# The last norm of a mixture-of-experts block without its mean, in a kernel of one core: centred expert weights, squares on ScalarE, y rows loaded in groups

### Which function is being tuned?

```python
h = _layernorm(x, axis=-1) * (1 + cb) + sb
logits = h @ Wg + bg
w = jax.nn.softmax(logits, axis=-1)
top_w, top_idx = jax.lax.top_k(w, K)                      # K = 2
top_w = top_w / (top_w.sum(axis=-1, keepdims=True) + EPS_GATE)
for e in range(num_experts):
    g = jax.nn.gelu(h @ W1[e] + b1[e], approximate=False)
    y = g @ W2[e] + b2[e]
    out = out + cw[:, e:e + 1] * y                        # cw: top_w in its expert's column, else 0
mu = out.mean(axis=-1, keepdims=True)
var = out.var(axis=-1, keepdims=True)
out = (out - mu) / jnp.sqrt(var + EPS_LN) * gamma + beta
return x + gb * out
```

### What was edited?

Four things. The rows of W2 and b2 are made to have mean 0 over the 128 outputs, on VectorE, ahead of the expert loop; every y row then has mean 0 and the last norm takes none off. The two rows of a token are combined as y1 + r y2, where r is the ratio of the two weights, so that the common factor drops out in the norm; the epsilon is scaled in its place (`eps_of`). ScalarE sums the squares of the combined rows with `accum_out` and takes the root, and VectorE multiplies by its reciprocal and by gamma in one instruction. The y rows are loaded in four groups (step 0, step 1, steps 2 and 3, steps 4 to 7), half of each by SyncE's queue and half by ScalarE's, and the stores of the last step are halved in the same way.

```diff
--- before.py
+++ after.py
@@ -190,10 +190,11 @@
             return ws(base - n, n)
 
         lgx = at(U * (E + 1))
-        zs, tws, tw1, tw2 = (at(U) for _ in range(4))
+        zs, tws, eps_of, squares_of = (at(U) for _ in range(4))
         tot8, nbk, endb, step_rows = (at(E) for _ in range(4))
         cmp32 = at(E * 32)
         ones_r = at(E)
+        w2_sums, b2_sums = at(E * FC), at(E)
         ebc, ebr = at(NB * E), at(NB * E)
         ebf, rbf, ebi, rbi = (at(NB) for _ in range(4))
         xg, ye = [at(RW) for _ in range(4)], [at(P) for _ in range(4)]
@@ -206,8 +207,7 @@
         idy = [at(1) for _ in range(4)]
         qk_flat = qk[:, :, :, :].rearrange("p n k w -> p (n k w)")
         wtab = qk_flat[:, 0:E * EW]
-        stb += [at(B * 6) for _ in range(4)]
-        lnb += [at(8 * B) for _ in range(4)]
+        stdC, rstdC = ([at(B) for _ in range(4)] for _ in range(2))
         GB = [at(P) for _ in range(2)]
         assert base <= WORK, base
         w2s = kv[:, 0:NT // 2].rearrange("p n b w -> p (n b w)")
...
@@ -276,6 +276,27 @@
 
 
         W_LOADS = 11
+
+        y_v = y_rows.rearrange("(b m i k) d -> b i m (k d)", b=B, i=C, k=2)
+        out_v = out.rearrange("b (n c i) d -> n b i c d", c=NC, i=C)
+        Y_GROUPS = ((0, 1), (1, 2), (2, 4), (4, NT))
+
+        def load_pairs(eng, half):
+
+            for m in range(4):
+                eng.wait_ge(S(f"y_stored{m}"), 16 * (NB // 4))
+            for g, (lo, hi) in enumerate(Y_GROUPS):
+                wait(eng, S(f"rows_in{g}"), 16 * (NB // 4))
+                for b in range(2 * half, 2 * half + 2):
+                    eng.dma_start(qk_flat[b * C:(b + 1) * C, lo * 2 * W:hi * 2 * W].rearrange("p (m w) -> p m w", w=2 * P),
+                                  y_v[b, :, lo * NC:hi * NC]).then_inc(S(f"rows_in{g}"), 16)
+
+        def store_out(eng, half, first, last):
+
+            for n in range(first, last):
+                eng.wait_ge(S("x3_ready"), n + 1)
+                for b in range(2 * half, 2 * half + 2):
+                    eng.dma_start(out_v[n, b], rows_of(xs[:, n], b)).then_inc(S("out_stored"), 16)
 
         @block.sync
         def _(sp):
@@ -334,19 +355,11 @@
                     load_rows(j * 4 + m, m)
 
 
-            for m in range(4):
-                sp.wait_ge(S(f"y_stored{m}"), 16 * (NB // 4))
-            y_v = y_rows.rearrange("(b n c i k) d -> n b i c (k d)", b=B, c=NC, i=C, k=2)
-            for n in range(NT):
-                m = n % 4
-                wait(sp, S(f"rows_in{m}"), 16 * (NB // 4 + B * (n // 4)))
-                for b in range(B):
-                    sp.dma_start(rows_of(qk_flat[:, n * 2 * W:(n + 1) * 2 * W], b), y_v[n, b]).then_inc(S(f"rows_in{m}"), 16)
-            out_v = out.rearrange("b (n c i) d -> n b i c d", c=NC, i=C)
-            for n in range(NT):
-                sp.wait_ge(S("x3_ready"), n + 1)
-                for b in range(B):
-                    sp.dma_start(out_v[n, b], rows_of(xs[:, n], b)).then_inc(S("out_stored"), 16)
+            load_pairs(sp, 0)
+            for n in range(NT - 1):
+                store_out(sp, 0, n, n + 1)
+                store_out(sp, 1, n, n + 1)
+            store_out(sp, 0, NT - 1, NT)
             sp.wait_ge(S("out_stored"), 16 * B * NT)
 
 
...
@@ -488,6 +501,7 @@
             nc.scalar.activation(lgx, lgx, ACT.Exp).then_inc(S("exp_ready"), 1)
             act.wait_ge(S("eb_ready"), 1)
             act.wait_ge(S("w1_in"), 16 * 3)
+            act.wait_ge(S("centred"), 1)
 
...
@@ -516,34 +530,27 @@
             gelu(NB - 1, 1)
 
 
-            def share(n, j, m):
-                act.wait_ge(S(f"rows_in{m}"), 16 * (NB // 4 + B) + 16 * B * j)
-                wait(act, S("x3_ready"), n - 3)
-                for b in range(B):
-                    last = nc.scalar.activation(ysum[m][:, b * P:(b + 1) * P], cols(qk_flat, (n * B + b) * 2 * P, P), ACT.Copy, scale=cols(tw1, n * B + b, 1))
-                last.then_inc(S("share_ready"), 1)
-
-            def deviation(n, m):
+            def squares(n):
+
+                act.wait_ge(S("pair_ready"), n + 1)
+                wait(act, S("square_ready"), n - 1)
+                for b in range(B):
+                    u = n * B + b
+                    last = nc.scalar.activation(ps[4 * (n % 2) + b][:, 0:P], ysum[n % 4][:, b * P:(b + 1) * P], ACT.Square, accum_out=squares_of[:, u:u + 1])
+                last.then_inc(S("square_ready"), 1)
+
+            def deviation(n):
+
                 act.wait_ge(S("varC"), n + 1)
-                ws4 = lnb[2 + m]
-                nc.scalar.activation(ws4[:, 5 * B:6 * B], ws4[:, 4 * B:5 * B], ACT.Sqrt).then_inc(S("stdC"), 1)
-
-            def scale_sums(n, m):
-
-                act.wait_ge(S("factors_ready"), n + 1)
-                ws4 = lnb[2 + m]
-                for b in range(B):
-                    last = nc.scalar.activation(ysum[m][:, b * P:(b + 1) * P], ysum[m][:, b * P:(b + 1) * P], ACT.Identity,
-                                                scale=ws4[:, 6 * B + b:6 * B + b + 1], bias=ws4[:, 3 * B + b:3 * B + b + 1])
-                last.then_inc(S("scaledC"), 1)
-
+                wait(act, S("rstdC"), n - 3)
+                nc.scalar.activation(stdC[n % 4], squares_of[:, n * B:(n + 1) * B], ACT.Sqrt).then_inc(S("stdC"), 1)
+
+            load_pairs(act, 1)
             for n in range(NT):
-                share(n, n // 4, n % 4)
-                if n >= 1: deviation(n - 1, (n - 1) % 4)
-                if n >= 2: scale_sums(n - 2, (n - 2) % 4)
-            deviation(NT - 1, 3)
-            scale_sums(NT - 2, 2)
-            scale_sums(NT - 1, 3)
+                squares(n)
+                if n >= 1: deviation(n - 1)
+            deviation(NT - 1)
+            store_out(act, 1, NT - 1, NT)
 
 
         @block.tensor
@@ -771,6 +778,8 @@
 
             def result(i, m, e):
                 pe.wait_ge(S("gelu_ready"), i + 1)
+                if isinstance(i, int):
+                    pe.wait_ge(S("centred"), 2)
                 wait(pe, S("y_ready"), i - 1)
                 for c in range(FC):
                     last = nc.tensor.matmul(ps[4 + m][:, 0:P], ge[m][:, c * P:(c + 1) * P], w2s[:, bass.ds(e * F + c * P, P)], start=(c == 0), stop=(c == FC - 1))
...
@@ -1197,8 +1206,18 @@
                 then(V.tensor_reduce(zs, lgx3[:, :, 0:E], AX, ALU.add))
                 then(V.tensor_scalar(zs, zs, EPS_GATE, 1.0, ALU.mult, ALU.add))
                 then(V.tensor_tensor(tws, zs, lgx3[:, :, E], ALU.add))
-                then(V.reciprocal(tw1, tws))
-                then(V.tensor_tensor(tw2, tw1, lgx3[:, :, E], ALU.mult))
+                then(V.scalar_tensor_tensor(out=eps_of, in0=tws, scalar=EPS_LN, in1=tws, op0=ALU.mult, op1=ALU.mult))
+
+            def centre(t, sums, k):
+
+                V.tensor_reduce(sums, t, AX, ALU.add).then_inc(S("row_sums"), 1)
+                dve.wait_ge(S("row_sums"), k + 1)
+                V.scalar_tensor_tensor(out=t, in0=sums.unsqueeze(2).to_broadcast(list(t.shape)), scalar=-1.0 / D, in1=t, op0=ALU.mult, op1=ALU.add).then_inc(S("centred"), 1)
+
+            dve.wait_ge(S("w1_in"), 16 * 3)
+            centre(wtab.rearrange("p (e w) -> p e w", e=E)[:, :, F + FC:EW], b2_sums, 0)
+            dve.wait_ge(S("w2_in"), 16)
+            centre(w2s.rearrange("p (r d) -> p r d", d=D), w2_sums, 1)
 
...
@@ -1244,46 +1263,45 @@
                 bias2(i, i % 4)
 
 
-            def sum_rows(n, m):
-                dve.wait_ge(S("share_ready"), n + 1)
-                for b in range(B):
-                    last = V.scalar_tensor_tensor(out=ysum[m][:, b * P:(b + 1) * P], in0=cols(qk_flat, (n * B + b) * 2 * P + P, P), scalar=cols(tw2, n * B + b, 1),
-                                                  in1=ysum[m][:, b * P:(b + 1) * P], op0=ALU.mult, op1=ALU.add)
-                last.then_inc(S("sum_ready"), 1)
-                dve.wait_ge(S("sum_ready"), n + 1)
-                wait(dve, S("scaledC"), n - 3)
-                statistics(n, 2 + m, "C", ysum[m], "factors_ready", 3)
-                dve.wait_ge(S("aggrC"), n + 1)
-                wait(dve, S("rstdC"), n - 3)
-                k = 2 + m
-                V.tensor_scalar(lnb[k][:, 4 * B:5 * B], lnb[k][:, 0:2 * B].rearrange("p (b s) -> p b s", s=2)[:, :, 1], EPS_LN, None,
-                                ALU.add).then_inc(S("varC"), 1)
-
-            def norm_factors(n, m):
+            def combine(n):
+
+                g = 0 if n < 1 else 1 if n < 2 else 2 if n < 4 else 3
+                dve.wait_ge(S(f"rows_in{g}"), 16 * (NB // 4 + B))
+                wait(dve, S("x3_ready"), n - 3)
+                y = ysum[n % 4]
+                for b in range(B):
+                    u = n * B + b
+                    last = V.scalar_tensor_tensor(out=y[:, b * P:(b + 1) * P], in0=qk_flat[:, u * 2 * P + P:(u + 1) * 2 * P], scalar=lgx3[:, u, E:E + 1],
+                                                  in1=qk_flat[:, u * 2 * P:u * 2 * P + P], op0=ALU.mult, op1=ALU.add)
```

(43 more changed lines are left out.)

### What does the profiler show before the change?

How to read it: one execution, slowest core, us unless ns; L and a number is a source line. 1 busy time by engine, 2 the same in 40 slices (tenths; PEclk the granted TensorE clock), 3 DMA queues, 4 the chain that set the end, 5 groups by cost and what they waited for, 6 DMA issues and landing times.

```text
span 517.4 us, 16620 instructions
## 1 busy us (share of the span) xinstructions
PE 322.4 (62%) x5629; PEld 255.6 (49%) x5630; DVE 359.0 (69%) x1207; ACT 248.8 (48%) x464; POOL 204.5 (40%) x191
## 2 busy tenths in 40 slices
PE   1599982137475674775752098888889989992000
PEld 1344431025354453554541088788788888882000
DVE  0776649256999998997987266666666666661996
ACT  1234456324555464455312245555556565561773
POOL 0022120011176686765766525545544443442000
PEclk9999995555665675555755589999999999997555
DMA  8799920220121235318201111212112211223943
GB/s 206 267 380 380 380 74 13 78 93 33 55 103 52 100 116 176 120 46 233 88 33 33 44 40 56 56 47 56 48 54 57 59 51 56 54 55 78 221 107 82
DMA packets 49938, 55.40 MB, mean 107 GB/s; under 512 B 9277, under 2 KB 32592, under 8 KB 49888
## 3 DMA queue, kind: packets, MB, share of 16 engines
q1 hardware_dynamic: 43920, 45.08, 29.1%
q0 software_dynamic: 4352, 8.47, 5.2%
q10 hardware_dynamic: 1616, 1.17, 0.8%
HBM read 25.50 MB, written 29.71 MB: 107 GB/s over the span
## 4 chain that ended last, share of the span: by engine, by line
PE 28%; DVE 26%; DMA 21%; issue 17%; SPq 3%; POOL 2%; ACT 2%; DVEq 1%; ACTq 0%; POOLq 0%
DMA work<-sorted_rows 12%; PE ps L769 7%; DMA work<-a_rows 7%; PE ps4x L579 3%; PE ps L761 2%; DVE work L1208 2%; PE ps4x L582 2%; DVE work L977 2%; DVE work L1016 2%; DVE work L1250 2%; PE ps L687 2%; PE ps L659 2%; PE ps L573 2%; PE ps L575 1%; PE ps4x L671 1%
## 5 line engine op out<-in xcount | busy, mean ns | idle before, releaser
L1380 POOL DMA_INDIRECT y_rows<-work x72 | 70.9, 985 | 97.1 <-DVE work L1223 91.8
L1336 POOL DMA_INDIRECT sorted_rows<-h2x,pos x64 | 72.5, 1133 | 28.5 <-issue 17.1
L769 PE MATMUL ps<-work,gz 128*128 128x128 f32 x576 | 80.5, 284 | 0.1
L776 PE MATMUL ps4x<-kv,work 128*128 x576 | 77.4, 277 | 0.9 <-ACT work L504 0.9
L504 ACT ACTIVATE work<-work 128x512 f32<-128x512 f32 x72 | 45.4, 630 | 67.0 <-DVE work L1218 43.6
L1218 DVE TENSOR_TENSOR work<-ps,gz 128x512 f32<-128x512 f32 x72 | 49.7, 690 | 38.6 <-PE ps L769 37.2
L769 PEld LDWEIGHTS ps<-work,gz 128*128 128x128 f32 x576 | 71.2, 195 | 2.2 <-issue 0.3
L776 PEld LDWEIGHTS ps4x<-kv,work 128*128 128x128 f32 x576 | 70.0, 192 | 1.5 <-issue 1.5
L499 ACT ACTIVATE gz<-qk 128x644 f32 x72 | 53.2, 740 | 13.9 <-issue 10.1
L977 DVE TENSOR_TENSOR_SCAN work<-work,diag 128x512 f32<-128x512 f32 x32 | 39.2, 1225 | 15.2 <-DMA work<-a_rows 15.2
L761 PE MATMUL ps<-ct,work 128*128 128x128 f32 x72 | 22.1, 307 | 34.3 <-DMA work<-sorted_rows 34.2
(11 more groups left out here) (199 smaller groups left out, 696.9 us busy)
## 6 DMA issues: line engine op xcount, KB each, us to landing
sorted_rows<-zero_rows SPq DMA_DIRECT2D x3, 5980.0 KB, 34.7
work<-a_rows SPq DMA_DIRECT2D x32, 256.0 KB
work<-sorted_rows SPq DMA_DIRECT2D x72, 65.0 KB, 1.8
qk<-y_rows SPq DMA_DIRECT2D x32, 128.0 KB, 4.5
xs<-in_x SPq DMA_DIRECT2D x32, 64.0 KB, 3.6
qk<-in_w SPq DMA_DIRECT2D x1, 2048.0 KB, 14.0
out_x<-xs SPq DMA_DIRECT2D x32, 64.0 KB, 1.8
y_rows<-work POOLq DMA_INDIRECT x72, 2.3
```

The costliest lines, as they stand in the source:

```text
L769: last = nc.tensor.matmul(ps[2 + m][:, c * P:(c + 1) * P], w1e[m4][:, c * P:(c + 1) * P], xTe[m], start=True, stop=True)
L776: last = nc.tensor.matmul(ps[4 + m][:, 0:P], ge[m][:, c * P:(c + 1) * P], w2s[:, bass.ds(e * F + c * P, P)], start=(c == 0), stop=(c == FC ...
L1336: nc.gpsimd.indirect_dma_start(sorted_rows, bass.IndirectOffsetOnAxis(ap=pos[q % 2][:, k * B + b:k * B + b + 1], axis=0), h2x[q % 2][:, b, ...
L1380: nc.gpsimd.indirect_dma_start(y_rows, bass.IndirectOffsetOnAxis(ap=idy[m].bitcast(I32), axis=0), ye[m], None, bounds_check=bound, oob_is_ ...
```

### What were the times without the change?

| | |
|---|---|
| time, median of 3 | 521.13 us |
| the profiled execution | 519.4 us, span 517.4 us |
| granted clock of TensorE, mean | 0.768 of full speed |
| DVE busy | 359.0 us (69%) |
| PE busy | 322.4 us (62%) |
| ACT busy | 248.8 us (48%) |
| chain that ended last | PE 28%, DVE 26%, DMA 21%, issue 17% |
| expert loop, first rows landed to last y rows stored | about 297 to 473 us |
| last stage, first y load to the end | about 473 to 517 us |

### Did it help?

New time over old: 0.9847, so faster.

The changed kernel takes 514.15 us (median of four, 512.13 to 515.1) against 521.34 us for the kernel before in the same comparison; the ratio is 0.9847, with a 95% interval of 0.9822 to 0.9873. The profiled execution took 515.1 us, its span is 513.1 us.

What follows compares the result with a forecast made beforehand. The prediction took VectorE to pace the last stage before, and the y loads at 223 GB/s to hold up the shortened steps after. 3.0 us won less 1.3 for centring gave 1.7 us, hence 519.3 us, range 516.8 to 521.8.

Steps and rivals of the forecast that it cites:

- 3.0 us won in the last stage: Last stage, first y load to last store: end at 510.9 against 513.13, plus 0.8 us from split stores, together 3.0 us.
- VectorE as the limit, 3.3 us a step: Last stage: without statistics, factors and wide gamma multiply, a VectorE step costs about 3.3 us; ScalarE's squares fit under that.
- The wait for the last group of loads (steps 4 to 7): Last stage: at 223 GB/s y loads end near 493.5; step 4 waits for its whole group, VectorE being ready at 491.
- What follows the fifth combination: Last stage from 493.5: four combinations, five variances, six residuals, 4.6 + 0.75 + 12 = 17.4 us, to 510.9.
- two saved issues, 0.8 us: End of last stage: splitting the last stores over two queues saves two issues of about 0.43 us, 0.8 us more.
- The centring, forecast to run 1.3 us over VectorE's idle time ahead of the expert loop: Behind the routing: centring takes some 11.3 us from 287.60 to 298.9, past the first copy at 297.54; loop starts 1.3 later.
- the one row it names, 0.74 us for 576: Before the expert loop: a VectorE reduction of 576 elements took 0.74 us, cited beside about 1.06 ns an element for centring.
- A function table that alternates on ScalarE between squares and roots, the way to 527 us: Last stage, rival: two 1.28 us table loads a step make ScalarE the limit at 4.8 us; chance of slower 0.17.
- The sum: Whole kernel: 3.0 us won in the last stage less 1.3 lost to centring is 1.7 us won.

### Why the direction was right and the size was not

The forecast was 519.3 us: 3.0 us won in the last stage, less 1.3 lost ahead of the expert loop. Measured were 514.15 us for 521.34, and a last stage 8.45 us shorter.

**The main cause of the outcome is VectorE's shorter step in the last stage.** The distance between two combinations (the instructions that add the two rows of each token) fell from 4.18 to 3.11 us. With the batch statistics alone put back on VectorE, in the place of ScalarE's squares, it was 4.41 us, the last stage went from 35.6 to 43.3 us, and the kernel took 522.13 us, 0.4% over the kernel before. So moving the statistics is worth 1.30 us a step, and the rest of what changed in the step costs 0.23. With the loads of the kernel before put back instead, the stage stayed at 35.7 us and the kernel at 514.75 us, with the same ratio to the kernel before as the whole change (0.9847). With the new loads alone in the kernel before, the time did not move (520.39 us, ratio 0.9998).

**VectorE as the limit, 3.3 us a step.** Right: it was 3.11 us. ScalarE's squares (0.26 to 0.28 us each, 0.19 us to read each sum, overlapping) took about 1.3 us of it and never held VectorE up.

**The wait for the last group of loads (steps 4 to 7): this step failed.** The prediction took the rate of the old loads, 223 GB/s, over to the new ones; 4.19 MB at that rate end 20 us into the stage, and the fifth combination would wait for them. They came at up to 346 GB/s, the flow fell off some 15 us into the stage, and the fifth combination began at 16.2 us without a wait, where 20.15 had been forecast. Of these 3.95 us, 2.5 are the wait that never came, and 1.45 come from VectorE's being ready sooner than the 17.65 us forecast. What follows the fifth combination took 16.57 us to the end of the last add where 17.4 had been forecast, 0.83 us, and the end 0.64 us less (below). These 5.4 us are what lies between the forecast of 3.0 us for the last stage and the 8.45 us measured. That 223 GB/s is no limit of SyncE's queue as such stood in the profile before: from 26 to 64 us it moved 380 GB/s there, from HBM to HBM, in packets of 2 KB where those of the y rows have 1 KB.

The reasoning that a late group stops VectorE was borne out where the rate was near the one it assumed: with both queues writing the same half of the partitions the loads made 225 GB/s, VectorE waited 3.77 us before the fifth combination, and the stage took 41.5 us, beside the 44.05 less 3.0 = 41.05 us of the forecast. That the two are so close is in part luck: the fifth combination began at 22.06 us and not at 20.15, and what follows it was 1.5 us shorter than forecast. With the groups on one queue the stage took 42.05 us.

Why the rate rose: the change gives partitions 0 to 63 to one queue and 64 to 127 to the other, so both halves are written at once. Exchanging two of the four loads between the queues, with nothing else touched, took the rate from 346 to 225 GB/s. On one queue, which goes through both halves in turn, the same groups made 201 GB/s. Of what was run, only two queues on different halves gave the high rate; one load over all partitions was not tried. The exchange also moves which part of `y_rows` in HBM is read at one time; no run tells that apart from the partitions. The Trainium skill, page "SBUF — State Buffer", section "Door 1: The DMA port swizzle", states that partitions 0 to 31 reach 8 of the 16 DMA ports of SBUF, that 0 to 63 reach the same 8, and 64 to 127 the other 8, with about 218 GB/s for 8 ports. The traces agree with that figure: windows of 4 us gave 197 to 237 GB/s for the groups on one queue, for the two queues on the same half and for the old loads on one queue (257 in the last window of the old loads, in which stores run beside them). The same page, under "Can I just issue two DMAs to hit both halves?", says no, with a gain of 6% measured. Here it was 54% (346 over 225, two queues on different halves over two on the same half), with loads of 256 and 512 KB on the queues of SyncE and ScalarE, and for this kernel the measurement decides.

**Where the 8.45 us lie.** The first combination starts 4.33 us after the first issue, where it was 5.78, as ScalarE no longer scales first: 1.45 us. From the first to the last combination it is 21.20 us for 26.32: 5.12 us, as five steps of 3.11 in the place of 4.18 give 5.3 and the waits for rows in the first two take 0.2 back. From the last combination to the end it is 10.07 us for 11.95: 1.88 us, of which the halved stores are 1.44 us (from the end of the last add 2.83 us for 4.27), where two saved issues, 0.8 us, had been forecast. No run puts these stores back alone, but the end took 2.8 to 3.0 us in all six profiles with them halved and 4.0 to 4.3 in the two without.

**The centring, forecast to run 1.3 us over VectorE's idle time ahead of the expert loop.** Right in the main at that place: 11.27 us of work for 11.3 forecast, and the first copy of turned rows starts 1.1 us later against the routing; without the centring that delay is gone. The forecast went by 1.06 ns an element, which the one row it names, 0.74 us for 576, doesn't give (1.28); the long instructions took 1.08, the short ones 1.2. The copy waits 0.46 us for the centring once its transposition is done, and the transposition itself comes 0.7 us later as the rows arrive later (see below). What the centring costs in the whole stays open. From the end of the routing to the first y load it is 185.75, 185.90 and 186.06 us in the three profiles without centring, and 186.12, 187.97, 188.13, 188.25 and 188.97 in the five with it: the latter are longer there by 0.1 to 3.2 us. The timed kernel without it (514.84 us, ratio 0.9860) was no faster than the one with it (0.9847).

**A function table that alternates on ScalarE between squares and roots, the way to 527 us.** It did not happen: one table load of 1.28 us stands in the whole last stage, before the first root.

**The sum.** 8.45 us in the place of 3.0, less the 1.3 for the centring, makes 7.15 us, and the medians differ by 7.2. That match is in part luck, as the 1.3 is the forecast and no measured term. The two profiled executions differ by only 4.3 us, which is 8.45 less 2.5 (188.25 less 185.75 from the end of the routing to the first y load) less 1.65: before the end of the routing, where no instruction is changed, the profile after is 1.65 us later. That point lay between 286.31 and 290.98 us in the eight profiles, and why is not known.

### What carries over to other kernels?

Before a grouped load is priced, look at which partitions are written at one time, not at the total rate of the old loads: here two queues on different halves of the partitions made 346 GB/s, two on the same half 225, and one that went through both in turn 201. A group is worth its wait only if it is whole before the engine that sets the pace needs its first step; with small loads in order the slower rate (237 GB/s) cost nothing here (35.7 us for the stage, and 35.6 with the grouped loads). In a stage where one engine is busy nearly all the time, the gain of moving work off it is about its duration times the steps (1.30 us a step here), and it shows best by putting that work back alone.

### What did the runs show of the hardware that was not expected?

One scatter by GpSimd took 1.52 us in the place of 0.96. It ran beside VectorE's 1,024-element centring instruction with two inputs in SBUF; those beside the reductions took 0.95 and 0.96 us, and in the kernel without the centring none at this place took longer. The Trainium skill, page "GPSIMD Engine Reference", section "8. Key points", states that GpSimd shares its SBUF interfaces with VectorE and meets contention from instructions with two SBUF inputs. The trace agrees; the last scatters came about 0.6 us later after the routing, and with them most of the 0.7 us by which the first rows of the expert loop were late.

The granted clock of TensorE rose later in most of the kernels with centring. Windows from the first transposition of the loop on, of the kernel before and of the kernel after (the clock is the third figure from the end):

```profile
299.05:301.05 2.00, 2.00 (x11) 2.00 (x11) 0.72 (x2) 0.00 (x0) 0.00 (x0) 0.50 0.12 33
301.05:303.05 2.00, 1.96 (x15) 1.61 (x14) 1.17 (x5) 1.85 (x3) 0.00 (x0) 0.95 0.00 0
```

```profile
303.43:305.43 2.00, 2.00 (x12) 2.00 (x11) 0.97 (x4) 1.37 (x2) 0.00 (x0) 0.50 0.00 0
305.43:307.43 2.00, 2.00 (x14) 2.00 (x14) 0.82 (x5) 1.37 (x2) 0.00 (x0) 0.67 0.13 31
```

Before, TensorE goes from 1.2 to 2.4 GHz some 4 us after its first transposition at 297.05, having been idle for 15.3 us before that; in the kernel after it takes some 7 us from 299.43, after 16 us of idle time. It was near 4 us in all three profiles without centring, about 7 us in four of the five with it, and about 5 in the fifth, which is also the one whose expert loop was as short as without (186.12 us to the first y load). Four to one is no proof that the centring does it.
